# Feed-forward rows taken from PSUM in another order, an earlier table load of ScalarE, and the last output row moved to VectorE

### What is the reference?

```
mod = (silu(c) @ wmod).reshape(4, 6, 1, 512)      # sa, ca, ga, sb, cb, gb
h = layernorm(x) * (1 + ca) + sa
Q, K, V = heads of h @ w.T + b;  Q = elu(Q) + 1;  K = elu(K) + 1
x = x + ga * ((Q @ (K^T V)) / (Q . sum K + 1e-8) @ wo.T + bo)
h = layernorm(x) * (1 + cb) + sb
gate, up = split(h @ w_gu.T)                       # 2 x 1408, fp4 values times scales per 128 inputs
y = (silu(gate) * up) @ w_down.T                   # 1408 -> 512
out = x + gb * y / sqrt(mean(y * y) + 1e-6)
```

### Which lines change?

In `modulate`, `h_full` is written from PSUM first, and `h_hi` is then rounded from `h_full` in SBUF instead of from PSUM. A silu of one column is issued in front of the statistics at the end of attention, so that its table is loaded there. In the first feed-forward block the silu of the step before comes behind both scaled copies of the first group, no longer between them. In the end, the fourth row is multiplied by the inverse root and the gate in one VectorE instruction and added by a second; before, ScalarE copied it and scaled it, GpSimd gated it and VectorE added it. The ScalarE copy out of PSUM stays.

```diff
@@ in adaln_block @@
+        table_row = ctx.enter_context(nc.sbuf_tensor("table_row", [P, 1], F32))
...
@@ -662,6 +663,7 @@
                     for c in range(2, KC):
                         modulate(*following(b, j), c) if next_in else then["modulate"](c)
             if b is None:
+                nc.scalar.activation(table_row[:], const_sb[:, C_ID:C_ID + 1], ACT.Silu)
                 for i in range(len(LAST_TILES)):
                     for t in range(TT - 1 if i == 2 else TT):
                         last_mean(act, i, t)
@@ -1471,7 +1473,7 @@
     def gate_at(last):
         return GATE_AT - 1 if last else GATE_AT
 
-    LAST_BY_VECTOR, LAST_BY_POOL = (0, 1, 3), (2,)
+    BY_POOL = 2
     LAST_BY_SP, LAST_BY_ACT = (0, 3), (1, 2)
 
     def store_last(eng, t):
@@ -1623,13 +1625,10 @@
 
         def finish():
 
-            pool.wait_ge(y_read, (NB - 1) * TT + 1)
-            nc.gpsimd.tensor_tensor(y_sb[:, TT - 1, :], y_sb[:, TT - 1, :], gb_all[:],
-                                    ALU.mult).then_inc(last_row_gated, 1)
-            for i, t in enumerate(LAST_BY_POOL):
-                pool.wait_ge(last_scaled, i + 1)
-                nc.gpsimd.tensor_tensor(o_last[:, t, :], y_sb[:, t, :], x_in[:, t, 0:D],
-                                        ALU.add).then_inc(last_ready[t], 1)
+            t = BY_POOL
+            pool.wait_ge(last_scaled, 1)
+            nc.gpsimd.tensor_tensor(o_last[:, t, :], y_sb[:, t, :], x_in[:, t, 0:D],
+                                    ALU.add).then_inc(last_ready[t], 1)
 
         return dict(blocks=lambda: pairs(pool, emit, finish))
 
@@ -1658,9 +1657,10 @@
             act.wait_ge(turned, n * KC + c + 1)
             act.wait_ge(mod_loaded, 16 * (n + 1))
             sh, sc = mod_now[:, 2 * KC + c:2 * KC + c + 1], mod_now[:, 3 * KC + c:3 * KC + c + 1]
-            nc.scalar.activation(h_hi[par][:, c, :], part[i][:], ACT.Identity, bias=sh, scale=sc).then_inc(h_hi_ready, 1)
             wait(act, h_ready, n * KC + c - 1)
             nc.scalar.activation(h_full[c % 2][:], part[i][:], ACT.Identity, bias=sh, scale=sc).then_inc(h_full_ready, 1)
+            act.wait_ge(h_full_ready, n * KC + c + 1)
+            nc.scalar.activation(h_hi[par][:, c, :], h_full[c % 2][:], ACT.Copy).then_inc(h_hi_ready, 1)
 
         def take_y(n, t):
 
@@ -1715,7 +1715,7 @@
                         act.wait_ge(scale_ready, 1)
                     nc.scalar.activation(acc[s][u][:], part[u][:], ACT.Identity,
                                          scale=scale[:, u, f, 0:1]).then_inc(acc_first, 1)
-                    if u == 0 and (f > 0 or not first):
+                    if u == (1 if first else 0) and (f > 0 or not first):
                         hidden(q - 1, 1 - s)
                 if first and f == 0:
                     att["last_mean"](act, 2, TT - 1)
@@ -1749,13 +1749,10 @@
             act.wait_ge(squares_ready, NB * TT)
             nc.scalar.activation(y_sb[:, TT - 1, :], y[TT - 1][:], ACT.Copy, scale=FP4_SCALE).then_inc(y_read, 1)
             act.wait_ge(rms_steps, 12 * NB)
-            for t in LAST_BY_POOL + (3,):
-                if t == TT - 1:
-                    act.wait_ge(last_row_gated, 1)
-                else:
-                    act.wait_ge(last_gated, t + 1)
-                nc.scalar.activation(y_sb[:, t, :], y_sb[:, t, :], ACT.Copy,
-                                     scale=rms[:, t:t + 1]).then_inc(last_scaled, 1)
+            t = BY_POOL
+            act.wait_ge(last_gated, t + 1)
+            nc.scalar.activation(y_sb[:, t, :], y_sb[:, t, :], ACT.Copy,
+                                 scale=rms[:, t:t + 1]).then_inc(last_scaled, 1)
             for t in LAST_BY_ACT:
                 store_last(act, t)
 
@@ -1887,14 +1884,17 @@
                 root(NB - 1, step)
             dve.wait_ge(rms_steps, 12 * NB)
             dve.wait_ge(last_gated, 2)
-            for t in LAST_BY_VECTOR:
-                if t < 2:
-                    nc.vector.scalar_tensor_tensor(o_last[:, t, :], y_sb[:, t, :], rms[:, t:t + 1], x_in[:, t, 0:D],
-                                                   ALU.mult, ALU.add).then_inc(last_ready[t], 1)
-                else:
-                    dve.wait_ge(last_scaled, 2)
-                    nc.vector.tensor_tensor(o_last[:, t, :], y_sb[:, t, :], x_in[:, t, 0:D],
-                                            ALU.add).then_inc(last_ready[t], 1)
+            t = TT - 1
+            dve.wait_ge(y_read, (NB - 1) * TT + 1)
+            nc.vector.scalar_tensor_tensor(y_sb[:, t, :], y_sb[:, t, :], rms[:, t:t + 1], gb_all[:],
+                                           ALU.mult, ALU.mult).then_inc(last_row_gated, 1)
+            for t in range(2):
+                nc.vector.scalar_tensor_tensor(o_last[:, t, :], y_sb[:, t, :], rms[:, t:t + 1], x_in[:, t, 0:D],
+                                               ALU.mult, ALU.add).then_inc(last_ready[t], 1)
+            t = TT - 1
+            dve.wait_ge(last_row_gated, 1)
+            nc.vector.scalar_tensor_tensor(o_last[:, t, :], y_sb[:, t, :], 1.0, x_in[:, t, 0:D],
+                                           ALU.mult, ALU.add).then_inc(last_ready[t], 1)
 
         return dict(unpack=unpack, take_scales=take_scales, split_first=split_first,
                     blocks=lambda: pairs(dve, emit, finish))
```

More of the change, by code:

```diff
@@ L144, in adaln_block @@
                             gu_down_words, gu_values_dram, shifts, shift_sb,
-                            last_stats, last_pair, last_work)
+                            last_stats, last_pair, last_work, table_row)
         ff = mlp(nc, ctx, att, banks, const_sb, gu_down_words, gu_values_dram, gu_scales, down_scales, scale16, scale,
@@ L182, in attention @@
               wq_t, wk_t, wv_t, wo_t, bq, bk, bv, bo, c_t, wmod, consts, words_dram, gu_values_dram, shifts, shift_sb,
-              last_stats, last_pair, last_work):
+              last_stats, last_pair, last_work, table_row):
     ident = const_sb[:, C_ID:C_ID + P]
```

### Where does the old version spend its time?

One profiled execution on the slowest core, in us unless ns is written; L12 is line 12 of the kernel. 1 busy time (PEld: TensorE's weight loads), 2 busy tenths in 40 slices (PEclk: granted clock), 3 DMA queues, 4 the chain that ended last, 5 costly groups with the idle time before them and its releaser, 6 DMA issues. The chain is left out here.

```text
span 1069.8 us, 16682 instructions
## 1 busy us (share of the span) xinstructions
PE 1033.8 (97%) x5668; PEld 802.1 (75%) x5668; DVE 835.6 (78%) x1547; ACT 520.6 (49%) x884; POOL 230.8 (22%) x194
## 2 busy tenths in 40 slices
PE   3998999999999999999999999999999999999996
PEld 2766777877787877557787887887877878878884
DVE  4655887888788858769977878878888788788787
ACT  4544462625352535456555464464464554653533
POOL 0000201300220012325511321312312313213223
PEclk9999999999999999999999999999999999999998
DMA  9514302412231314344301030030210210200202
GB/s 344 226 50 139 128 21 80 149 45 102 98 102 55 103 61 158 110 161 169 119 1 40 1 103 28 3 127 1 65 65 1 89 40 1 89 1 1 89 1 79
DMA packets 29609, 86.80 MB, mean 81 GB/s; under 512 B 5204, under 2 KB 6612, under 8 KB 24152
## 3 DMA queue, kind: packets, MB, share of 16 engines
q1 hardware_dynamic: 26264, 70.38, 19.6%
q10 hardware_dynamic: 2256, 8.09, 1.9%
q0 software_dynamic: 1008, 7.34, 1.6%
HBM read 63.17 MB, written 22.63 MB: 80 GB/s over the span
## 5 line engine op out<-in xcount | busy, mean ns | idle before, releaser
L1853 DVE SCALAR_TENSOR_TENSOR acc<-bank,scale,acc 128x512 f32<-128x512 f32 x528 | 369.5, 744 | 99.7 <-PE bank L114 97.9
L114 PE MATMUL bank<-h_hi,gu_w 128*128 128x512 f32 x704 | 284.1, 403 | 2.7 <-DVE acc L1853 1.0
L114 PE MATMUL bank<-h_lo,gu_w 128*128 128x512 f32 x704 | 276.8, 393 | 0.0
L114 PE MATMUL bank<-down_w,hid_hi 128*128 128x512 f32 x704 | 217.6, 390 | 0.2
L1615 POOL TENSOR_TENSOR hid_lo<-gate,hid_hi 128x512 fp32r<-128x512 f32 x87 | 112.7, 1295 | 397.3 <-ACT hid_hi L1687 397.3
L1716 ACT ACTIVATE acc<-bank,scale 128x512 f32<-128x512 f32 x176 | 120.5, 685 | 126.0 <-PE bank L114 125.9
L114 PEld LDWEIGHTS bank<-h_hi,gu_w 128*128 128x128 f32 x704 | 131.9, 187 | 46.6 <-ACT h_full L1663 12.6
L114 PEld LDWEIGHTS bank<-down_w,hid_hi 128*128 128x128 f32 x704 | 131.6, 188 | 31.5 <-issue 2.1
L114 PEld LDWEIGHTS bank<-h_lo,gu_w 128*128 128x128 f32 x704 | 132.2, 188 | 29.5 <-issue 0.2
L114 PE MATMUL bank<-down_w,hid_lo 128*128 128x512 f32 x352 | 139.2, 395 | 0.0
L1687 ACT ACTIVATE hid_hi<-gate 128x512 fp32r<-128x512 f32 x87 | 55.0, 632 | 151.3 <-DVE gate L1836 149.1
(11 more groups left out here) (193 smaller groups left out, 1603.8 us busy)
## 6 DMA issues: line engine op xcount, KB each, us to landing
x_in<-x_after_attention SPq DMA_DIRECT2D x8, 1028.0 KB, 4.8
x_in<-in_x SPq DMA_DIRECT2D x8, 1024.0 KB, 5.3
x_res<-x_after_attention SPq DMA_DIRECT2D x7, 1028.0 KB, 6.2
x<-in_x SPq DMA_DIRECT2D x7, 1024.0 KB, 5.5
out<-o_sb POOLq DMA_DIRECT2D x7, 1024.0 KB, 8.8
words<-in_gu_down_words SPq DMA_DIRECT2D x22, 256.0 KB, 2.6
gate_up_values<-words SPq DMA_DIRECT2D x22, 256.0 KB, 2.0
gu_w<-gate_up_values SPq DMA_DIRECT2D x11, 512.0 KB, 8.1
```

The source lines that it names most:

```text
L114: last = nc.tensor.matmul(out, stationary, moving, start=start_first and i == 0, stop=stop_last and i == len(parts) - 1)
L1853: nc.vector.scalar_tensor_tensor(acc[s][u][:], part[(2 * g + u) % 4][:], scale[:, u, f, g:g + 1], acc[s][u][:], ALU.mult, ALU.add).then_in ...
```

### What were the times without the change?

| What | Value |
|---|---|
| Time, median of three runs | 1072.74 us (1072.18 to 1072.82) |
| Profiled execution, its time / its span | 1071.47 us / 1069.8 us |
| TensorE matmul busy | 1033.8 us (97%) |
| VectorE / ScalarE / GpSimd busy | 835.6 us (78%) / 520.6 us (49%) / 230.8 us (22%) |
| ScalarE `h_hi` from PSUM (L1661) | 28 times, mean 778 ns |
| ScalarE `h_full` from PSUM (L1663) | 28 times, mean 783 ns |
| ScalarE silu (L1682) | 88 times, mean 624 ns |
| VectorE last row, tensor_tensor (L1896) | once, 1.72 us, from 1064.92 us |

### Did it help?

New time over old: 0.9923, so faster.

The changed kernel takes **1064.51 us** (median of four runs, 1064.26 to 1065.48) against 1072.77 us before (median of four, 1072.18 to 1072.82): ratio 0.9923, 95% interval 0.9908 to 0.9938, so 8.3 us less. The forecast was 1062.2 us with a range of 1060.2 to 1064.8.

The account below looks back on a forecast made before the run. The prediction took TensorE to bound the feed-forward part, its matmuls following each other every 0.23 us. Terms of -8.1, -1.2 and -1.2 us summed to -10.5 us, so 1062.2 us, range 1060.2 to 1064.8.

Parts of the forecast that it names:

- The bank: Transposed quarter in the feed-forward part: full rows first free its bank one ScalarE pass earlier, closing 28 gaps, -8.1 us.
- The silu table: Second feed-forward step: table load no longer sits between two scaled copies, so VectorE and TensorE wait less, -1.2 us.
- The end: After the last matmul: root ends 0.95 us sooner without GpSimd's gating, VectorE passes save 0.3 us; -1.2 us.
- this danger: At the end of the kernel: the remaining GpSimd sum may still hold VectorE up, so the gain could be only 0.4 us.
- The strongest way to the other side: Feed-forward: later rounding stalls VectorE's split and sums, TensorE waits 28 times 0.5 us; 1076.2 us; slower by over 0.2%: 0.02.

### Why was the prediction right, and where its gain was too large?

**The main cause.** The kernel is 8.3 us faster mainly because TensorE gets a PSUM bank back one ScalarE pass earlier. Before, TensorE wanted the bank of the transposed quarter 28 times while ScalarE was still writing the full rows from it, 12.6 us of waiting for the weight loads; with the full rows first, no such wait is left. The order of the two passes alone, put on the kernel before, gave 1064.96 us and took 7.0 us off the feed-forward part in the trace. The changed kernel with TensorE waiting for both passes again took 1071.59 us. In that run ScalarE's second pass was as short as in the changed kernel (0.63 us against 0.78 before), so the shorter pass is not what helps.

**The bank, forecast at 8.1 us less, 28 places of 0.29 us.** The mechanism and the size of one place were right: 24 of the places, in the second to the seventh block, gave 6.78 us, 0.28 us each. The step that failed is counting the first block's four places like the others: the new order alone saved 0.18 us there, not 1.16. In the seventh step of that block VectorE stands for a load of packed weights, which the queue issues right behind three stores of 1 MB each. Three of the four places come ahead of matmul 3,266, behind which TensorE feels that wait. The table follows the first block; times are in us, counted from matmul 3,090 (three ahead of the block's first), and a gain is against the kernel before.

| Kernel | Load issued | VectorE's wait for it ends | Gain just ahead (matmul 3,266) | Gain behind (matmul 3,282) | Gain at matmul 3,501 |
|---|---|---|---|---|---|
| Before | 34.77 | 43.91 | | | |
| New order of the passes alone | 34.80 | 43.93 | 0.70 | -0.02 | 0.18 |
| Earlier table and later silu alone | 34.01 | 43.23 | 1.04 | 0.69 | 0.70 |
| Whole change | 34.00 | 43.12 | 1.51 | 0.79 | 0.98 |

Behind the wait, each kernel is ahead by what VectorE could go on sooner, within 0.01 us. The new order had gained 0.70 us ahead of it, but the load had been issued no sooner (the first place's 0.16 us had been lost again by then) and came no sooner, so all of it was given back; the 0.18 us that are left come from the fourth place. With that load left out of the changed kernel, the first block was 1.26 us shorter (97.83 against 99.09 us).

**The silu table, forecast at 1.2 us less, between 0.5 and 2.** The step was that TensorE loses the time of a table load between two scaled copies in the second step. The local gain was there: with this part alone the matmul behind the gap came 1.09 us sooner. Some 0.3 us of it was lost again within ten matmuls, at banks that VectorE had not yet read, and at matmul 3,501 0.70 us was left. Unlike the bank's gain it was kept, because it came before the load was issued and moved the load with it: the load was issued 0.76 us sooner, and VectorE could go on 0.68 us sooner. The two parts do add up in the first block: 0.18 and 0.70 us alone, 0.98 us together. It is each of them that was put too high, 2.4 us in all.

The Trainium skill, "ScalarE: Activation LUTs", section "What ACT_TABLE_LOAD costs", gives a table load about 1283 ns, and with its drain about 2.66 us for a switch of tables. The load in the trace before is 1283 ns as well, but the silu starts 1.29 us behind the start of the load and no drain of its own shows; for this case the measured 1.29 us decides.

**The end, forecast at 1.2 us less, between 0.4 and 1.5.** This step failed outright: the last stretch became 0.25 us longer. Its first half was right: without the gating on GpSimd the inverse root ended 0.95 us sooner behind the last matmul. Its second half had four VectorE passes of 0.71 us in place of two and a sum of 1.72 us, and so 0.3 us less. What it missed is that the 1.72 us were no price of the sum: 1.0 us of it was standing beside GpSimd's sum of row three, which ran from 1064.35 to 1066.08 us. The sum of row four takes 0.68 us now that GpSimd is silent beside it, and before it ended 0.55 us behind GpSimd's, just as the slow pass does now. As that GpSimd sum stayed, the 1.0 us did not go but moved to the pass of row two: the passes of rows one and two took 2.41 us in place of 1.42. Four passes and the 1.0 us came to 3.68 us, before 3.09. So the fourth row was ready only 0.35 us sooner (7.55 us behind the start of the last matmul, before 7.90). The prediction named this danger, but priced it too low. With GpSimd's sum left out the two passes took 1.41 us, and the last stretch was 10.36 us in place of 11.26.

The Trainium skill, "GPSIMD Engine Reference", section "8. Key points", says that GpSimd shares its SBUF interfaces with VectorE and that instructions with two SBUF inputs contend. By that rule the new passes of rows one and two, each with two SBUF tensors, are exposed, and the traces agree: 2.41 us beside GpSimd and 1.41 without. Sums that read one tensor from PSUM are not slowed in the same traces: 1.41 us for two at 953.20 us in the trace before, with GpSimd at work from 954.02.

Why the last stretch grew although the row came sooner is argued, not shown. Row two is now ready 0.6 us ahead of row four, where it was 1.7 us ahead before, so their stores run together, and the queue that stores the fourth row waits 2.9 us for the last one to land, before 2.3. In the run without GpSimd's sum the two rows were 0.6 us apart as well, and that wait was 3.0 us.

**The strongest way to the other side**, that the later rounding would stall VectorE's split of the rows into high and low, did not come about: the high rows were ready 0.66 us behind the full rows, and VectorE took them over 3 us later. Waits behind VectorE's sums from 476 us on grew by 1.2 us in all.

**The sum.** The stretches behind the attention part give -0.98 - 6.78 + 0.25 = -7.5 us against the -10.5 forecast; the timed 8.3 us, whose interval is 6.7 to 9.9 us, holds that. The range of 1060.2 to 1064.8 us held the time near its upper end; the centre was 2.3 us too low, by the first block and the end. That the time fell inside the range is in part luck: 7.5 us off 1072.8 would be 1065.3 us, just above it.

### What carries over to other kernels?

When a producer waits for a buffer that is read twice, copy it out once in full and derive the second result from the copy; the price of a place is the slip of the producer's beat (0.28 us), not the whole wait in the table (0.45 us). Where such places stand ahead of a wait for a load in the same stage, ask when the load is issued: what was gained while it was on its way was lost at the wait (0.70 us), and what was gained before it was issued was kept but for 0.1 us (0.79 us behind the table load's place, 0.70 at the end). Moving work from GpSimd to VectorE pays only if GpSimd is really silent then: one sum of 1.7 us left on it kept VectorE standing for 1.0 us, and the end came no sooner. And a long instruction in a trace is not a price until it is known what ran beside it: the sum of the fourth row took 1.72 us beside GpSimd's and 0.68 us without.

### What did the runs show of the hardware?

- A VectorE pass with two SBUF tensors stood 1.0 us behind a GpSimd sum between SBUF tensors (1.75 us in place of 0.74). Before the change the sum of the fourth row did so too (1.72 us, now 0.68), and so did a step on 4 columns (1.11 us in place of 0.16). GpSimd's sum was itself 1.72 us, where its other sums of two SBUF tensors of this size took 1.29 to 1.30.
- ScalarE's copy of 512 columns took 595 ns from PSUM and 633 ns from SBUF, both with fixed scale; with bias and scale per partition it took 777 ns from PSUM. The high rows became cheaper by the missing operands, not by leaving PSUM. The Trainium skill, "ScalarE: Activation LUTs", section "What ACT_TABLE_LOAD costs", puts each such operand at about 93 ns; 777 - 595 is 182 for two, which agrees.
- A load of 256 KB that takes 2.6 us from issue to landing in the median of its kind took 7.7 us right behind three stores of 1 MB on the same queue. No run took the stores away, so that they are the reason is not shown.
